# Plain float32 expert products in place of three float32r passes, with the shares applied on GpSimd

### What does this kernel compute?

```python
hs = einsum('bsd,ndf->nbsf', x, sw1) + sb1              # one shared expert
shared_out = einsum('nbsf,nfd->bsd', _swiglu(hs), sw2) + sb2.sum(0)
probs = softmax(x @ gate_w + gate_b)
topk_probs, topk_idx = top_k(probs, 2)
cw = sum(one_hot(topk_idx, 8) * topk_probs[..., None], axis=2)
hr = einsum('bsd,edf->ebsf', x, rw1) + rb1              # eight routed experts
out_e = einsum('ebsf,efd->ebsd', _swiglu(hr), rw2) + rb2
return shared_out + einsum('ebsd,bse->bsd', out_e, cw)
```

### What does the change do?

Both hidden products and the output product of each expert, and the product that adds the output biases, become one matmul on plain float32 operands. The splits into high and low parts disappear: of the weights (once, on GpSimd), of the normalised rows and the gated rows (ScalarE and GpSimd), and of the shares. VectorE now writes the gated rows from PSUM into a ring of four SBUF buffers, `gm`; GpSimd multiplies them by the broadcast shares into `gw`, which TensorE reads. The second hidden product of a slot, and silu, now wait for the gating two slots earlier and not for the weighing (`gate_free`). The copies of the shares shrink from three to one.

```diff
+        def gate_free(eng, g, p):
+            if p == 2:
+                eng.wait_ge(s["f_ws"], g + 1)
+            else:
+                reached(eng, s["f_g"], g * NE + p - 2 if p > 2 else (g - 1) * NE + p + NX - 2)
...
-            def e_low(g, p, par):
-                g, p, par, o = slot_ahead(g, p, par, 1)
-                i = g * NX + p
-                pool.wait_ge(s["f_hi"], i + 1)
-                reached(pool, s["f_o"], i - 1)
-                pool.tensor_tensor(gl[:, o, :], gw[:, p % 3, :], fp(gh[:, o, :]),
-                                   ALU.subtract).then_inc(s["f_lo"], 1)
...
+            def e_weigh(k, g, p, par, turn):
+                if p + 3 >= NX and par == 1:
+                    turn = turn + 1
+                g, p, par, o = slot_ahead(g, p, par, 3)
+                if p == 0:
+                    return
+                e, i = ORD[p], g * NX + p
+                pool.wait_ge(broadcast_in(par, e), 16 * (turn + 1 + k * NG // 2))
+                pool.wait_ge(s["f_g"], g * NE + p)
+                reached(pool, s["f_o"], i - 2)
+                pool.tensor_tensor(gw[:, p % 3, :], gm[:, p % GM, :], cwB[:, par, e, :],
+                                   ALU.mult).then_inc(s["f_w"], 1)
...
-            def e_high(g, p, par):
...
-                act.activation(gh[:, o, :], gw[:, p % 3, :], ACT.Copy).then_inc(s["f_hi"], 1)
...
                 for j in range(2):
-                    reached(pe, s["f_w" if j else "f_s"], g * NX + p - 1)
-                    w = slice(j * F, (j + 1) * F)
-                    m = mm3(pe, PS[:, 2 * o + j, :], w1h[:, e, w], w1l[:, e, w], fxh[:, par, :], fxl[:, par, :])
+                    if j == 0:
+                        reached(pe, s["f_s"], g * NX + p - 1)
+                    else:
+                        gate_free(pe, g, p)
+                    m = pe.matmul(PS[:, 2 * o + j, :], w1[:, e, j * F:(j + 1) * F], fxh[:, par, :], start=True, stop=True)
...
-                    pe.wait_ge(s["f_c3"], g + 1)
-                    pe.matmul(PS[:, 4, :], b2r[:], cw3[:], start=True, stop=False)
-                pe.wait_ge(s["f_lo"], g * NX + p + 1)
-                mm3(pe, PS[:, 4, :], w2h[:, e, :], w2l[:, e, :], gh[:, o, :], gl[:, o, :],
-                    start=False, stop=(p == NX - 1)).then_inc(s["f_o"], 1)
+                    pe.wait_ge(s["f_ctc"], g + 1)
+                    pe.matmul(PS[:, 4, :], b2[:], cwT[:], start=True, stop=False)
+                    pe.wait_ge(s["f_ws"], g + 1)
+                else:
+                    pe.wait_ge(s["f_w"], g * NE + p)
+                pe.matmul(PS[:, 4, :], w2[:, e, :], gw[:, p % 3, :], start=False, stop=(p == NX - 1)).then_inc(s["f_o"], 1)
...
                 if p == 0:
-                    reached(dve, s["f_lo"], i - 2)
-                h = PS[:, 2 * o + 1, :]
-                m = dve.scalar_tensor_tensor(gw[:, 0, :] if p == 0 else h, h, b1[:, ORD[p], 1:2], sil[:, o, :],
-                                             ALU.add, ALU.mult)
-                m.then_inc(s["f_g"] if p > 0 else s["f_w"], 1)
+                    reached(dve, s["f_o"], i - 2)
+                else:
+                    reached(dve, s["f_w"], g * NE + p - GM)
+                m = dve.scalar_tensor_tensor(gw[:, 0, :] if p == 0 else gm[:, p % GM, :], PS[:, 2 * o + 1, :],
+                                             b1[:, ORD[p], 1:2], sil[:, o, :], ALU.add, ALU.mult)
+                m.then_inc(s["f_g"] if p > 0 else s["f_ws"], 1)
```

More of the change, by code:

```diff
@@ L5 @@
 N_W = 8
-N_F = 11
+N_F = 7
 N_T = 6
@@ L9 @@
 N_TPC = 8
-N_DVE = 15
+N_DVE = 11
 SPN = 15
@@ L66, in hybrid_block_kernel @@
         half = sb("half", [P, T])
[L67 to L70, removed]
+        w2 = sb("w2", [F, NX, D])
+        w1 = sb("w1", [P, NX, 2 * F])
         NC = 2 * NX + 2 + 4
@@ L76, in hybrid_block_kernel @@
         cb = b1n[:, 2 * NX + 2:]
[L77 to L80, removed]
+        b2 = sb("b2", [NX, D])
         gws = sb("gws", [P, NE])
@@ L139, in hybrid_block_kernel @@
         wi = part(0, [6, D])
-        w1s = part(0, [NX, 2 * F])
-        w2s = part(0, [NX, D])
         wsc = part(0, [TAPS * 2, D])
@@ L200, in hybrid_block_kernel @@
         frs = sb("frs", [P, G4])
[L201 to L204, removed]
+        GM = 4
+        fxh = sb("fxh", [P, 2, GT])
+        gm = sb("gm", [P, GM, GT])
         cwB = part(0, [2, NE, GT])
@@ L212, in hybrid_block_kernel @@
         g1 = sb("g1", [P, 6, G4])
-        cwt = sb("cwt", [P, 2, G4, 3 * R3])
-        cwT = sb("cwT", [K3, GT])
-        cw3 = sb("cw3", [K3, GT], f32r)
+        cwt = sb("cwt", [P, 2, G4, NX])
+        cwT = sb("cwT", [NX, GT])
         cw_dram = nc.dram_tensor("cw_rows", (2, NE, GT), f32).ap()
@@ L223, in hybrid_block_kernel @@
         all_lg = {n: (lgs if n in (1, 2, 8, 9) else lgp)[:, n] for n in range(12)}
-        names = """ld_x ld_w ld_m ld_s su_w su_bc su_bcs su_rot su_mf su_m su_tp su_tpc su_dve su_fin su_n2 su_sc su_c0 ld_t ld_f su_bt
+        names = """ld_x ld_w ld_m ld_s su_bc su_bcs su_rot su_mf su_m su_tp su_tpc su_dve su_fin su_n2 su_sc su_c0 ld_t ld_f su_bt
             a_bn a_ag a_ve a_rs a_xn a_tr a_kh a_kl a_xf a_qp a_qh a_ql a_vp a_vf a_S a_nm a_nb a_ex a_pt a_ptc
@@ L231, in hybrid_block_kernel @@
             m_st m_h m_y4 m_sq m_ms m_rr m_yt m_ytc m_o m_x m_pad o_done""".split()
-        names += """f_bn f_ag f_ve f_rs f_nm f_xn f_tr f_xh f_xf f_xl f_gl f_lg f_th f_cw f_ct f_ctc
-            f_h f_s f_g f_w f_hi f_lo f_o f_yc f_yb f_x f_wr f_c3""".split()
+        names += """f_bn f_ag f_ve f_rs f_nm f_xn f_tr f_xh f_xf f_gl f_lg f_th f_cw f_ct f_ctc
+            f_h f_s f_g f_w f_ws f_o f_yc f_yb f_x f_wr""".split()
         for k in (0, 1):
@@ L311, in shares_to_all @@
                 g = g + k * NG
-                sp_.wait_ge(s["f_ctc"], 2 * g + 1)
+                sp_.wait_ge(s["f_ctc"], g + 1)
                 for j in range(NE // CH):
                     reached(sp_, broadcast_in(par, j * CH), 16 * (g // 2))
-                reached(sp_, s["f_w"], (g - 1) * NX)
+                reached(sp_, s["f_w"], (g - 1) * NE)
                 sp_.dma_start(cw_dram[par], cwT[0:NE]).then_inc(s["f_wr"], 16)
@@ L338, in _ @@
                 if b == 0:
-                    sp_.wait_ge(s["f_w"], NG * NX - NX)
+                    sp_.wait_ge(s["f_w"], NG * NE - NE)
                 reached(sp_, s["m_L"], (b - 1) * T)
@@ L394, in e_group @@
+            def e_group(k, g, par, n_after, turn, beside=None):
                 for p in range(NX):
-                    if p + 1 < NX or n_after > 0:
-                        e_low(g, p, par)
+                    if p == 1 and n_after > 1:
+                        e_power(g + 2)
+                    if p + 3 < NX or n_after > 0:
+                        e_weigh(k, g, p, par, turn)
                     if beside is not None:
                         beside(g - (NG - 4), p)
-                    if p == 4 and n_after > 0:
-                        e_shares_lo(g + 1)
@@ L401, in e_group @@
[L401 to L406, removed]
             pool.memset(ones[:], 1.0).then_inc(s["su_dve"], 1)
@@ L410, in _ @@
                 pool.memset(rank[:, :, e:e + 1], float(NE - e)).then_inc(s["su_dve"], 1)
[L411 to L414, removed]
+            pool.memset(cwt[:, :, :, NE:NX], 1.0).then_inc(s["su_dve"], 1)
             pool.wait_ge(s["su_dve"], N_DVE)
@@ L434, in attend @@
                 norm_power(b, 0)
-                if last:
-                    e_rows_lo(0, 0)
                 norm_power(b, 1)
@@ L440, in _ @@
             attend(0, False)
[L442 to L453, removed]
             with pool.Fori(1, B - 1) as b:
@@ L459, in experts @@
                 g0 = k * NG
[L461 to L466, removed]
+                e_weigh(k, g0 + 0, -2, 0, 0)
+                e_weigh(k, g0 + 0, -1, 0, 0)
+                e_group(k, g0 + 0, 0, 2, 0)
+                e_group(k, g0 + 1, 1, 2, 0)
                 with pool.Fori(1, NG // 2 - (2 if k == 0 else 1)) as i:
-                    e_group(g0 + 2 * i, 0, 2)
-                    e_group(g0 + 2 * i + 1, 1, 2)
+                    e_group(k, g0 + 2 * i, 0, 2, i)
+                    e_group(k, g0 + 2 * i + 1, 1, 2, i)
                 if k == 0:
                     for j in range(4):
-                        e_group(NG - 4 + j, j % 2, min(2, 3 - j), m_first)
+                        e_group(k, NG - 4 + j, j % 2, min(2, 3 - j), NG // 2 - 2 + j // 2, m_first)
                 else:
-                    e_group(g0 + NG - 2, 0, 1)
-                    e_group(g0 + NG - 1, 1, 0)
+                    e_group(k, g0 + NG - 2, 0, 1, NG // 2 - 1)
+                    e_group(k, g0 + NG - 1, 1, 0, NG // 2 - 1)
             experts(0)
@@ L528, in sequence @@
                         e_power(NG)
-                    if last and t == 2:
-                        e_rows_lo(NG, 0)
                     if last and t == 4:
                         e_power(NG + 1)
-                    if last and t == T - 1:
```

(68 more changed lines are left out.)

### What does the profiler show before the change?

One profiled execution on the slowest core, in us unless ns is written; L12 is line 12 of the kernel. 1 busy time (PEld: TensorE's weight loads), 2 busy tenths in 40 slices (PEclk: granted clock), 3 DMA queues, 4 the chain that ended last, 5 costly groups with the idle time before them and its releaser, 6 DMA issues. The chain is left out here.

```text
span 1544.0 us, 28374 instructions
## 1 busy us (share of the span) xinstructions
PE 1438.5 (93%) x7836; PEld 1189.0 (77%) x7836; DVE 1129.5 (73%) x3201; ACT 901.5 (58%) x1773; POOL 752.7 (49%) x802
## 2 busy tenths in 40 slices
PE   4999999999999999998999999999998999999998
PEld 3888888886777777766888778788876777777776
DVE  5677777777777777876786676767776777777775
ACT  3555555566666666675555455455435666666665
POOL 1220000025666666754544544545565666666665
PEclk9999999999999999999999999999999999999999
DMA  5000000012331331231101101101102233233232
GB/s 164 13 1 0 0 0 0 0 37 82 103 110 60 104 110 60 105 110 56 56 2 56 56 1 55 55 1 56 56 1 97 83 118 112 80 116 113 79 117 76
DMA packets 42267, 96.49 MB, mean 62 GB/s; under 512 B 4499, under 2 KB 24394, under 8 KB 41162
## 3 DMA queue, kind: packets, MB, share of 16 engines
q1 hardware_dynamic: 37964, 92.95, 17.3%
q10 hardware_dynamic: 4222, 2.60, 0.6%
HBM read 90.68 MB, written 4.85 MB: 62 GB/s over the span
## 5 line engine op out<-in xcount | busy, mean ns | idle before, releaser
L384 POOL TENSOR_TENSOR kl<-AF,kh 128x512 fp32r<-128x512 f32 x288 | 370.7, 1288 | 230.5 <-ACT kh L676 230.5
L1523 DVE SCALAR_TENSOR_TENSOR PS<-PS,b1n,AF 128x512 f32<-128x512 f32 x256 | 193.9, 758 | 114.5 <-ACT AF L667 110.7
L288 PE MATMUL PS<-AR,w1h 128*128 128x512 f32 x576 | 234.8, 408 | 18.6 <-DVE AF L1538 17.1
L667 ACT ACTIVATE AF<-PS,b1n 128x512 f32<-128x512 f32 x288 | 197.2, 685 | 90.8 <-PE PS L290 90.7
L290 PE MATMUL PS<-AR,w1l 128*128 128x512 f32 x576 | 227.5, 395 | 0.0
L289 PE MATMUL PS<-AR,w1h 128*128 128x512 f32 x576 | 227.0, 394 | 0.0
L676 ACT ACTIVATE kh<-AF 128x512 fp32r<-128x512 f32 x288 | 181.3, 629 | 58.9 <-PE PS L290 46.1
L1538 DVE TENSOR_TENSOR AF<-PS,AF 128x512 f32<-128x512 f32 x256 | 176.9, 691 | 10.8
L288 PEld LDWEIGHTS PS<-AR,w1h 128*128 128x128 f32 x576 | 108.2, 188 | 69.0 <-DVE AF L1538 43.5
L1212 PE MATMUL PS<-wt,AF 128*128 128x256 f32 x512 | 132.5, 405 | 0.0
L290 PEld LDWEIGHTS PS<-AR,w1l 128*128 128x128 f32 x576 | 108.4, 188 | 25.6
(11 more groups left out here) (273 smaller groups left out, 3132.6 us busy)
## 6 DMA issues: line engine op xcount, KB each, us to landing
AF<-cw_rows SPq DMA_DIRECT2D x128, 512.0 KB, 5.4
AF<-decay_rows SPq DMA_DIRECT2D x8, 2048.0 KB, 7.1
X<-in_L_attn_a_Q_dram SPq DMA_DIRECT2D x8, 512.0 KB, 4.1
out_dram<-X SPq DMA_DIRECT2D x16, 256.0 KB, 2.3
AF<-in_L_ffn_rw_dram ACTq DMA_DIRECT2D x1, 1024.0 KB
AF<-in_L_ffn_rw_dram ACTq DMA_DIRECT2D x1, 512.0 KB
cw_rows<-cwT SPq DMA_DIRECT2D x32, 16.0 KB
AF<-in_L_attn_b_W_in_dram ACTq DMA_DIRECT2D x1, 384.0 KB
```

The source lines that it names most:

```text
L288: pe.matmul(dst, ah, bh, start=start, stop=False)
L384: pool.tensor_tensor(gl[:, o, :], gw[:, p % 3, :], fp(gh[:, o, :]), ALU.subtract).then_inc(s["f_lo"], 1)
L667: act.activation(sil[:, o, :], PS[:, 2 * o, :], ACT.Silu, bias=b1[:, ORD[p], 0:1]).then_inc(s["f_s"], 1)
L1523: m = dve.scalar_tensor_tensor(gw[:, 0, :] if p == 0 else h, h, b1[:, ORD[p], 1:2], sil[:, o, :], ALU.add, ALU.mult)
```

### What were the times without the change?

| What | Value |
|---|---|
| Median of 3 runs | 1546.03 us (1543.2 to 1549.98) |
| The profiled execution's own time | 1545.83 us |
| Its span | 1544.0 us |
| Granted TensorE clock, mean | 0.988 |
| TensorE matmul busy | 1438.5 us (93%) |
| TensorE weight load busy | 1189.0 us (77%) |
| VectorE busy | 1129.5 us (73%) |
| ScalarE busy | 901.5 us (58%) |
| GpSimd busy | 752.7 us (49%) |

### What was expected?

TensorE was taken to set the time in both expert stretches. 1546 us, plus 157 us for dearer products and bias (4.9 us a group, 32 groups), minus 26 us of recovered waits, gave 1677 us, range 1648 to 1708.

### What happened to the run time?

The kernel now needs 6.0% more time.

The kernel became slower: 1641.86 us median of 3 runs (1636.74 to 1644.88) against 1546.03 us, ratio 1.0605 with a 95% interval of 1.0556 to 1.0655. The change is 96 us; the forecast was 131 us (1677 us, 1648 to 1708), so the way was right and the time lies 6 us under the range. The profiled execution took 1636.74 us with a span of 1634.9 us.

The account below looks back on a forecast made before the run.

Parts of the forecast that it names:

- the price of a plain float32 product: Expert products on TensorE: each costs 0.16 us more as one plain float32 product, 4.3 us more a group.
- The moved weighing: Weighing on GpSimd: estimated 10 us a group against about 27 us, with three slots of lead, so it shouldn't limit.
- the term for recovered waits: TensorE's waits in expert groups: 0.4 us at the shares' transpose and as much elsewhere recovered, 26 us back.
- The bias: Bias product on TensorE, once a group: from one pass of 0.23 us to 0.86 us, 0.6 us more.
- The other side: Expert products on TensorE stream at 0.46 us, about 207 us less, near 1350 us; chance of over 0.5% faster 0.04.

### Why the time rose, and why by less than forecast

**The main cause is the price of a plain float32 product on TensorE.** In both expert layers TensorE was already nearly full (325.57 us of 340 in the first), and the change made each of 864 products dearer: 0.86 us for one plain float32 product of 512 columns against 0.70 us for three float32r passes of 0.23 us. That fewer matmuls are written does not help. With three float32r passes put back into the changed kernel, no low parts made and little else altered but the operands' type (the low-order parts are left out), it took 1512.6 us instead of 1641.9: the products alone are 129 us, more than the whole loss of 96 us. The forecast of this step, 0.16 us a product or 4.3 us a group of four row tiles, was met: groups of 26.63 us against an average of 22.36 us are 4.27 us apart. The Trainium skill, "FP8 and Floating Point Precision", section "TensorE Precision Notes", says that true FP32 takes four passes through the array. The trace agrees in size, though it shows two records for such a product and not four: 0.86 / 4 = 0.215 us, close to the 0.23 us of one float32r pass here.

**The moved weighing was harmless, as forecast.** With the weighing alone put back on VectorE, the changed kernel took 1644.7 us against 1641.9. GpSimd's multiplication takes 1.29 us, once in a slot of 2.6 us or more, and has three slots of lead.

**The step that failed is the term for recovered waits.** The prediction held that what the change takes off the other engines ends few of TensorE's waits. It took 0.4 us a group of wait at the transpose of the shares, and as much again elsewhere, for which it gave no measurement: 0.8 us, 26 us in all. The groups say about 1.8 us: 23.14 us before (92.58 us for four groups, between the bias products of the first two lines below), plus 1.0 us for the dearer bias, less the 22.36 us with three passes and no splits (67.07 us for three groups, between the last two). Over 32 groups that is about 58 us.

```profile
488.18 0.39 PE L1013 MATMUL PS<-cw,b2r 73*128 73x512 f32 x1
...
580.76 0.40 PE L1013 MATMUL PS<-cw,b2r 73*128 73x512 f32 x1
```

```profile
498.96 0.69 PE L967 MATMUL PS<-cwT,b 9*128 9x512 f32 x1
...
566.03 0.69 PE L967 MATMUL PS<-cwT,b 9*128 9x512 f32 x1
```

The error was one of reading. The idle time printed beside a matmul begins at the modelled end of the matmul before it, and that end lies about 0.17 us after the next one could have started (a pass is 0.40 us long in the record, and the next one starts after 0.23); shorter waits vanish, longer ones are cut. In the 340 us from 360 to 700 us of the kernel before, nearly 15 groups, the matmuls' printed waits come to 13 us, where 1.8 us a group makes 26 us. The weight loads' printed waits come to 38 us there, which is too much: in one place they show 0.50 us where TensorE lost 0.34 us from start to start, because a load usually starts a pass ahead of its matmul.

**Most of those waits came from the splits.** With three passes but no splits (again without the low-order parts), and VectorE gating and weighing in PSUM as before the change, the kernel took 1523.9 us. It still has the plain bias, about 32 us by its timeline, so what the splits cost the kernel before is estimated at 1545 + 32 - 1524 = 53 us. Releasing PSUM at the gating is worth about 8 us more, taking the weighing off VectorE about 3, both with overlapping intervals; these sums include the earlier start told of below, about 5 us, and so come to a little more than the 58 us. Which of the splits made the waits, ScalarE's high part or GpSimd's low part, was not tried.

**The bias was mis-sized the other way.** The prediction put it at 0.6 us more a group. It costs 1.25 us in its slot (3.83 against 2.58 us) instead of 0.23, so 1.0 us more; the late starts of the bias and of the product behind it are in this figure.

**The sum.** A group: +4.27 for the products, +1.0 for the bias, -1.8 of waits, 3.5 us; times 32 that is about 112 us. The first and the last term are both taken from the 22.36 us of the groups with three passes, so that they add up to the 3.5 us between 23.14 and 26.63 us is no test of them. Against the forecast of 131 us, the waits take off about 32 us more and the bias adds about 12. The remaining 16 us to the measured 96 lie outside the steady groups. The first hidden product starts at 331.06 us instead of 335.90, before any expert work, of which no run isolated the cause. The first group of each layer grew by 1.5 us only, and the last groups of the first layer, with state-space work beside them, by 2.1 to 2.6. And the state-space part, from the last expert matmul of the first layer to the first of the second, was 5.7 us shorter in the profiled execution, 439.4 against 445.1 us, at a mean granted clock of 0.98 against 0.96. With the weighing alone put back on VectorE it took 444.0 us at 0.97, so it is likely to vary from execution to execution, and nothing here ties it to the change.

**The other side did not come near.** It was that plain products would stream at 0.46 us, for 1350 us. They take 0.86; and even at one pass of 0.23 us a product, with the low-order parts left out, the kernel took 1396 us, with TensorE busy for 276 us of 340 at a granted clock of 0.80 and waiting most for VectorE. So the 1350 us was probably too low as well; no run has products of 0.46 us.

### What carries over to other kernels?

Price a matmul by its spacing in a dense stretch of the same type and shape, never by the number of matmuls written: one plain float32 product cost 3.7 float32r passes here. Where TensorE looks full, take its waits from start-to-start times: here the idle times printed beside the matmuls showed half of what was lost, and those beside the weight loads half as much again. And a change can be right in its side work and wrong in its core: the lighter pipeline of this one, with three passes kept, was 2.2% faster than the kernel before (the low-order parts left out, so it is a price and not a replacement).

### What was not expected of the hardware?

A VectorE multiplication of two 128x512 float32 operands in SBUF took 692 ns with GpSimd nearly idle, and 1410 ns on average where GpSimd was subtracting two SBUF operands beside it (GpSimd 1388 ns instead of 1288). With one of the operands in PSUM it took 691 ns beside the same subtraction. With the ring added alone, the kernel before took 128 us longer; its granted clock also fell, to a mean of 0.947 from 0.988, and no run separates the two. The changed kernel avoids the conflict: while GpSimd weighs from the ring there, VectorE's gating reads one operand from PSUM and takes 750 ns, against 758 before. The Trainium skill, "SBUF — State Buffer", section "Who interferes with whom", states that a VectorE instruction with two SBUF inputs contends with a GpSimd instruction that reads SBUF; the traces agree, with 1410 ns beside the subtraction against 692.
